# Context loads of the second attention: from SP's direct DMAs to POOL's indirect gathers

## The chip, the cores and the metric

The kernel runs on one core of a Trainium2 chip. The metric is the device time of one execution in microseconds (us). The five engines are TensorE (PE), VectorE (DVE), ScalarE (ACT), GpSimd (POOL) and SyncE (SP). Each executes its own program in order, and they meet at semaphores: an instruction can wait until a semaphore has reached a value, and raises one when it is done.

## The reference

Two Flamingo-style layers work on `x` of 32 batches x 128 tokens x 128 features, with a context of 32 x 77 x 128. Each layer adds a gated cross-attention and a gated mixture of experts:

```python
x = x + jnp.tanh(g_xattn[0]) * _L0_xattn_ref(_layernorm(x), ctx_1024, w_q, w_k, w_v)          # one head
x = x + jnp.tanh(g_ffn[0])   * _L0_ffn_ref(_layernorm(x), Wg, W1, b1, W2, b2)                 # 8 experts, 2 chosen
x = x + jnp.tanh(g_xattn[1]) * _L1_xattn_ref(_layernorm(x), ctx_1024, ctx_1024, mask, ...)    # 16 heads of 8
x = x + jnp.tanh(g_ffn[1])   * _L1_ffn_ref(_layernorm(x), W_gate_router, ...)                 # 8 experts and a shared one
```

The change touches the third line: its keys and values are products of the context with `wk1` and `wv1`.

## The kernel before, in words

The 32 batches are worked on in eight groups of four. There are four stages one after the other, one for each line of the reference: the first attention (names with `a_`), the first experts (`b_`), the second attention (`c_`), the second experts (`d_`). The whole `x` stays in SBUF as `x_all`. The order of each engine's work is written out by hand: each stage has a function for each engine (`pe_c`, `act_c`, `dve_c`, `pool_c`, `sp_c` for the second attention), and the functions of an engine run one after the other.

The context lies in HBM transposed, as `ctxT` with 128 rows (features) and 8 x 312 columns, 312 for a group (four batches of 77 keys and one column of padding). A group's context goes into one of the two halves of `ctxg`, by the group's parity. Both attentions read it from there: stage A loads all eight groups, and the second attention loads them again.

The second attention is a pipeline over groups. In step c, PE works on the scores of group m = c−1 while it prepares group a = c, finishes group t = c−2 and turns the normalised rows of group u = c−3. A step has sixteen slots (`for i in range(NQ)`). In slot 0 PE does `prepare(a, 0)`: it waits for the context of group a (`c_ctx`), and multiplies it with `wk1` into the keys (L1255). In slot 3 come the queries, in slot 6 `prepare_values` (L1266), which raises `v_ready` and is the last to read the group's half of `ctxg`. Scores (L1280, L1281) come in each odd slot, transposes of the probabilities (L1290) and the products with the values (L1305) in between. DVE takes maximum and shift of the scores (L1461, L1467), ACT the exponentials (L1407). Group 0 is prepared earlier, near the end of stage B.

SP's program in the second attention (`sp_c`) does five things for each group in this order: `load_context` (L1207, waits until the values of the group two before have read their half), `spread_keys` (L1212) and `place_keys` (L1223), which move the keys through HBM into the layout of the scores, `spread_queries` (L1228) and `place_queries` (L1237).

POOL's program (`pool_c`) first clears buffers (L1569 to L1577). Then, for each group t = c−2 in turn, it adds the projection's bias to `x_all` (`add_bias`, L1581), waits for DVE's moments of that group (L324, in slot 12 of the step), makes the inverse deviation (L332, L333) and normalises the group's rows (L348, L352). PE turns these rows in slot 1 of the next step (L362). In between stages A and B, POOL runs `pool_clear` (L1592), which waits for a point in stage B and clears the first key buffer (L1595). The main program of POOL is otherwise idle there.

The line that the change takes out of SP's program is

```python
sp.dma_start(ctxg[:, a.parity, :], ctxT[:, a.cols(GK)]).then_inc(c_ctx[a.parity], 16)
```

Of the kernel before, what the change touches and what calls it, by code (L numbers as in the profile page):

```python
# [25 lines left out]
BF16 = mybir.dt.bfloat16  # L26
F16 = mybir.dt.float16
U8 = mybir.dt.uint8
ALU = mybir.AluOpType
ACT = mybir.ActivationFunctionType  # L30
AX = mybir.AxisListType
# [5 lines left out]
NG = NB // TG  # L37
# [3 lines left out]
GK = TG * SK  # L41
# [69 lines left out]
def pipeline4(eng, step, drain=3):  # L111

    def groups(i, c):
        return [Group(i, c - k) if c - k >= 0 and (i is not None or c - k < NG) else None for k in range(4)]
    for c in range(4):
        step(*groups(None, c))
    with eng.Fori(0, (NG - 4) // 2) as i:
        step(*groups(i, 4))
        step(*groups(i, 5))
    for c in range(NG, NG + drain):  # L120
        step(*groups(None, c))
# [33 lines left out]
def flamingo_kernel(nc, x, ctxT, mask, gates, ident_in, rank_in, weights, wq0, wk0, wv0T,  # L155
# [5 lines left out]
    def sb(name, shape, dt=F32):  # L161
        return scope[0].enter_context(nc.sbuf_tensor(name, shape, dt))
# [7 lines left out]
    def sem(name):  # L170
        return ctx.enter_context(nc.semaphore(name))

    with ctx:
# [44 lines left out]
        eb1 = sb("eb1", [P, E])  # L218
        mask_u8 = sb("mask_u8", [P, S2], U8)
        mask_f = sb("mask_f", [P, SK])  # L220
# [4 lines left out]
        ctxg = sb("ctxg", [P, 2, GK])  # L225
# [49 lines left out]
        def wait_apart(eng, s, value):  # L275
# [7 lines left out]
            else:  # L283
                eng.tensor_tensor(spare_q[:], half_neg[0:1, 0:1], half_neg[0:1, 0:1], ALU.add)


        class LayerNorm:
# [39 lines left out]
            def pool_rstd(self, q, g):  # L327
# [3 lines left out]
                link = Link(q, self.pchain, g, 1)  # L331
                link(q.tensor_scalar(ve[:, p, :], m[:, p, :, 1], EPS, None, ALU.add))  # L332
                q.tensor_tensor(rs[:, p, :], ve[:, p, :], half_neg[:], ALU.pow).then_inc(self.rstd_ready, 1)  # L333

            def dve_norm(self, v, g):
# [3 lines left out]
                for t in range(TG):  # L339
                    ins = v.tensor_scalar(xo[:, p, t, :], x_all[:, g.tile(t), :], m[:, p, t, 0:1],  # L340
                                          rs[:, p, t:t + 1], ALU.subtract, ALU.mult)
                ins.then_inc(self.xn_ready, 1)

            def pool_norm(self, q, g):
# [3 lines left out]
                q.tensor_tensor(xo[:, p], x_all[:, g.tiles(), :],  # L348
                                m[:, p, :, 0:1].broadcast_to([P, TG, D]), ALU.subtract).then_inc(self.centred, 1)
                q.wait_ge(self.rstd_ready, g.at(1, 1))  # L350
                q.wait_ge(self.centred, g.at(1, 1))
                q.tensor_tensor(xo[:, p], xo[:, p], rs[:, p, :].unsqueeze(2).broadcast_to([P, TG, D]),  # L352
                                ALU.mult).then_inc(self.xn_ready, 1)

# [150 lines left out]
        a_k_ready, a_v_ready = sem("a_keys_ready"), sem("a_values_ready")  # L505
# [195 lines left out]
        class Route:  # L701
# [9 lines left out]
            def link(self, v, ins):  # L711
                Route.links += 1
                ins.then_inc(s_rchain, 1)
                v.wait_ge(s_rchain, Route.links)
# [130 lines left out]
        class ExpertPass:  # L845
# [24 lines left out]
            def before(self, eng, s, g, k, back):  # L870

                if g.i is None and self.n * g.c + k - back < 0:
                    return
                eng.wait_ge(s, g.at(self.n, k - back + 1))
# [277 lines left out]
        mx1 = sb("c_mx", [P, 2, 2 * HQ])  # L1152
        v4 = sb("c_v4", [S2, 2, TG, NH, 2 * VC])
        above = sb("c_above_b_buffers", [P, 1152])
        kb0 = sb("c_kb0", [P, NC4, HQ, TG, SK], F32R)
        kb1 = w_lo[:, s0:s0 + TG * NC4 * GK].rearrange("p (c j b k) -> p c j b k", c=NC4, j=HQ, b=TG)
        kb = (kb0[:], kb1)
        c_ctx = [sem("c_ctx_loaded0"), sem("c_ctx_loaded1")]
        u_ready, u_act, u_read = sem("c_prep_ready"), sem("c_prep_high"), sem("c_prep_read")
        v_ready, v_copied = sem("c_values_ready"), sem("c_values_copied")  # L1160
# [11 lines left out]
        def qhl(a):  # L1172
            return q_first if a.i is None and a.c == 0 else q_later

        def own_columns(p, r):
            o = v4[:, p].rearrange("s b (c r j) w -> s (b c) r j w", c=2, r=2, j=HQ)
            return o[:, :, r, :, r * VC:(r + 1) * VC]
# [22 lines left out]
            return route_buffers(HEAD1, above[:])  # L1200

        def sp_c(sp):
            def load_context(a):
                if a.i is None and a.c < 2:
                    sp.wait_ge(a_v_ready, NG)
                before(sp, v_ready, 1, a, 0, 2)
                sp.dma_start(ctxg[:, a.parity, :], ctxT[:, a.cols(GK)]).then_inc(c_ctx[a.parity], 16)  # L1207

            def spread_keys(a):
                p = a.parity  # L1210
                before(sp, u_read, NU, a, 0)
                sp.dma_start(k_dram[p], khl.bitcast(F32)).then_inc(k_spread[p], 16)  # L1212

            def place_keys(a):
                p = a.parity
                if a.i is None and a.c < 2:
                    sp.wait_ge(kb_zero, a.c + 1)
                sp.wait_ge(k_spread[p], a.pair(16, 16))
                for s, part in enumerate((0, 1, 0)):
                    for j in range(HQ):  # L1220
                        r = 32 * s + DH * j
                        src = k_dram[p, :, part, :].rearrange("(c j d) k -> j d c k", c=NC4, j=HQ)[j]
                        sp.dma_start(kb[p][r:r + DH, :, j, :, :].rearrange("d c b k -> d c (b k)").bitcast(F32), src).then_inc(qk_in[p], 16)  # L1223

            def spread_queries(a):
                p = a.parity
                before(sp, u_read, NU, a, 1)
                sp.dma_start(q_dram[p], qhl(a).bitcast(F32)).then_inc(q_spread[p], 16)  # L1228

            def place_queries(a):  # L1230
                p = a.parity
                sp.wait_ge(q_spread[p], a.pair(16, 16))
                if a.i is None and a.c == 0:
                    sp.wait_ge(xb.used, NG * E)
                for s, part in enumerate((0, 0, 1)):
                    src = q_dram[p, :, part, :].rearrange("(c r) t -> r c t", c=NC4)
                    sp.dma_start(qs[32 * s:32 * s + 32, p, :, :].bitcast(F32), src).then_inc(qk_in[p], 16)  # L1237

            def step(a, m, t, u):
                if a:  # L1240
                    load_context(a)
                    spread_keys(a)
                    place_keys(a)
                    spread_queries(a)
                    place_queries(a)
            pipeline4(sp, step)
        sp_parts.append(sp_c)

        def pe_c(pe, early_only=False):
# [316 lines left out]
        def pool_c(q_):  # L1566
            q_.wait_ge(xb.used, NG * E)
            q_.wait_ge(ln2.xn_ready, NG)
            q_.memset(v4[:], 0.0).then_inc(v_zero, 1)  # L1569
            q_.wait_ge(v_zero, 1)  # L1570
            for p in range(2):
                for r in range(2):
                    q_.memset(own_columns(p, r)[:, :, :, DH:VC], 1.0).then_inc(pv_zero, 1)
            q_.wait_ge(ln2.lo_done, NG)
            q_.wait_ge(s_m0e, 2)
            q_.wait_ge(q_spread[0], 16)
            q_.memset(kb[1].bitcast(F32), 0.0).then_inc(kb_zero, 1)  # L1577

            def add_bias(t):
                xt = x_all[:, t.tiles(), :]  # L1580
                q_.tensor_tensor(xt, xt, bo_all[:].unsqueeze(1).broadcast_to([P, TG, D]), ALU.add).then_inc(c_bias, 1)  # L1581

            def step(a, m, t, u):
                if t:
                    add_bias(t)
                    ln3.pool_rstd(q_, t)
                    ln3.pool_norm(q_, t)
            pipeline4(q_, step)
        pool_parts.append(pool_c)


        def pool_clear(q_):  # L1592

            q_.wait_ge(xb.scaled, E - 2)
            q_.memset(kb[0].bitcast(F32), 0.0).then_inc(kb_zero, 1)  # L1595

# [327 lines left out]
```

## Time and profile before

| | us |
|---|---|
| median of 3 runs | 712.69 (711.29 to 715.35) |
| profiled execution, first to last instruction (span) | 713.0 |
| PE busy | 636.3 (89%) |
| DVE busy | 541.7 (76%) |
| ACT busy | 428.6 (60%) |
| POOL busy | 119.0 (17%) |

No time of the profiled execution is listed apart from its span. Busy time is the union of an engine's instructions, without branches, semaphores and the issuing of DMAs. "PEclk" is the clock of TensorE that was granted, as a share of full speed. The DMA queues moved 29.38 MB in the span, at a mean of 41 GB/s. The context of both attentions was loaded by 16 DMAs of 156 KB each, eight for each attention.

### The profile page before, as it was taken

How to read it: one execution, taken by the hardware profiler on the slowest of the kernel's cores; microseconds unless marked ns; L12 is line 12 of the kernel's file. 1: busy time of each engine (PE TensorE's matmuls, PEld its weight loads, DVE VectorE, ACT ScalarE, POOL GpSimd, SP SyncE). 2: the span in 40 equal slices, each digit the busy share in tenths (PEclk: the TensorE clock that was granted, in tenths of full speed). 3: DMA queues.
4: the chain of work that ended last, by engine and by line, in shares of the span. 5: the costliest groups of instructions: out<-in, count | busy, mean ns of one | idle time of the engine just before them, and what ended most of it. 6: DMA issues, size and time to landing. Idle time of an engine off the chain costs nothing.

```text
span 713.0 us, 12515 instructions
## 1 busy us (share of the span) xinstructions
PE 636.3 (89%) x4078; PEld 499.7 (70%) x4078; DVE 541.7 (76%) x1235; ACT 428.6 (60%) x667; POOL 119.0 (17%) x143
## 2 busy tenths in 40 slices
PE   4766876999999999998599999999997799999996
PEld 3655664778778778776477767777765667788884
DVE  1666566889889879877578787787787569988885
ACT  3353331877777777775277776776775265555553
POOL 4756440110000000000500222022022100000000
PEclk9697655999999999999699999999999699999999
DMA  4422000000000000010244223323400000000000
GB/s 157 122 90 83 32 11 0 1 0 1 2 0 0 0 0 0 0 53 29 70 106 129 81 73 106 101 69 87 118 2 1 0 1 8 24 16 15 15 16 29
DMA packets 23708, 29.38 MB, mean 41 GB/s; under 512 B 3313, under 2 KB 17522, under 8 KB 23666
## 3 DMA queue, kind: packets, MB, share of 16 engines
q1 hardware_dynamic: 23666, 28.84, 14.0%
q8 instruction: 23, 0.38, 0.2%
q14 instruction: 19, 0.16, 0.1%
HBM read 19.99 MB, written 8.85 MB: 40 GB/s over the span
## 4 chain that ended last, share of the span: by engine, by line
PE 72%; DVE 15%; ACT 4%; issue 4%; POOL 2%; DMA 1%; SPq 0%; DVEq 0%; POOLq 0%; ACTq 0%
PE psum L414 13%; PE psum L416 13%; PE psum L415 13%; PE psum L1290 5%; PE psum L1305 3%; DVE c_mx L1461 3%; PE psum L1280 2%; DVE c_sm L1467 2%; PE psum L362 2%; PE psum L557 2%; PE psum L1281 2%; PE psum L957 2%; PE psum L1636 2%; PE psum L576 1%; PE psum L1330 1%
## 5 line engine op out<-in xcount | busy, mean ns | idle before, releaser
L414 PE MATMUL psum<-xh,w_hi 128*128 (+1 forms) x248 | 102.6, 414 | 0.4 <-ACT b_hr L1023 0.4
L1402 ACT ACTIVATE c_pt<-psum 77x512 f32<-77x512 f32 x128 | 74.7, 586 | 46.9 <-PE psum L1290 46.9
L415 PE MATMUL psum<-xl,w_hi 128*128 (+1 forms) x248 | 99.1, 400 | 0.0
L416 PE MATMUL psum<-xh,w_lo 128*128 (+1 forms) x248 | 98.9, 399 | 0.0
L1023 ACT ACTIVATE b_hr<-psum,b1s 128x512 f32<-128x512 f32 x128 | 80.8, 685 | 15.6 <-PE psum L416 15.5
L907 DVE TENSOR_TENSOR b_hl<-b_hs,b_hh 128x1024 fp32r<-128x1024 f32 x64 | 78.2, 1221 | 15.5 <-ACT b_hh L901 15.5
L1083 DVE TENSOR_TENSOR b_hs<-b_hr,psum 128x1024 f32<-128x1024 f32 x64 | 77.8, 1215 | 14.6 <-ACT b_hr L1023 13.0
L901 ACT ACTIVATE b_hh<-b_hs 128x1024 fp32r<-128x1024 f32 x64 | 67.9, 1061 | 33.2 <-PE psum L416 33.1
L1290 PE MATMUL psum<-ident,c_pf 128*77 128x128 f32 x512 | 74.8, 283 | 0.3 <-ACT c_pt L1402 0.3
L1290 PEld LDWEIGHTS psum<-ident,c_pf 128*77 128x77 f32 x512 | 58.3, 150 | 14.7 <-issue 10.2
L1461 DVE TENSOR_REDUCE c_mx<-psum 128x8 f32<-128x616 f32 x64 | 50.9, 795 | 18.9 <-PE psum L1281 18.5
L1407 ACT ACTIVATE c_pf<-c_sm,zero_col,exp_scale 128x616 f32<-128x616 f32 x64 | 57.4, 896 | 11.9 <-DVE c_sm L1467 11.7
L1467 DVE TENSOR_TENSOR c_sm<-psum,c_mx 128x616 f32<-128x616 f32 x64 | 51.2, 800 | 6.5
L414 PEld LDWEIGHTS psum<-xh,w_hi 128*128 128x128 f32 x248 | 47.8, 193 | 11.0 <-ACT b_hr L1023 0.9
L416 PEld LDWEIGHTS psum<-xh,w_lo 128*128 128x128 f32 x248 | 47.2, 190 | 11.5
L415 PEld LDWEIGHTS psum<-xl,w_hi 128*128 128x128 f32 x248 | 47.6, 192 | 9.4
L1693 ACT ACTIVATE d_hr<-psum 128x512 f32<-128x512 f32 x56 | 33.5, 598 | 33.2 <-PE psum L416 33.0
L1280 PE MATMUL psum<-mask_bf,ident_bf 128*128 128x312 bf16 x128 | 39.4, 314 | 15.2 <-DVE c_sm L1467 12.8
L901 ACT ACTIVATE d_hh<-d_hs 128x512 fp32r<-128x512 f32 x56 | 35.4, 632 | 29.0 <-DVE d_hs L1748 17.5
L414 PE MATMUL psum<-b_hh,w_hi 128*128 128x512 f32 x128 | 51.1, 399 | 0.9 <-DVE b_hl L907 0.9
L416 PE MATMUL psum<-b_hh,w_lo 128*128 128x512 f32 x128 | 50.6, 396 | 0.0
L415 PE MATMUL psum<-b_hl,w_hi 128*128 128x512 f32 x128 | 50.4, 394 | 0.0
(208 smaller groups left out, 1251.2 us busy)
## 6 DMA issues: line engine op xcount, KB each, us to landing
w_hi<-c_q_spread SPq DMA_DIRECT2D x24, 256.0 KB
stage<-in_weights SPq DMA_DIRECT2D x8, 576.0 KB, 4.0
c_q_spread<-w_hi SPq DMA_DIRECT2D x7, 512.0 KB, 3.1
ctxg<-in_ctxT SPq DMA_DIRECT2D x16, 156.0 KB, 4.3
c_k_spread<-w_lo SPq DMA_DIRECT2D x8, 312.0 KB, 2.2
x_all<-in_x SPq DMA_DIRECT2D x8, 256.0 KB, 2.9
out_dram<-x_all SPq DMA_DIRECT2D x8, 256.0 KB, 2.3
c_kb<-c_k_spread SPq DMA_DIRECT2D x48, 39.0 KB
```

Of the source, the lines that this page charges most:

```text
L414: pe.matmul(o, wh, h, start=start, stop=False)
L415: pe.matmul(o, wh, l, start=False, stop=False)
L416: return pe.matmul(o, wl, h, start=False, stop=stop)
L901: a_.activation(*self.high(q), ACT.Copy).then_inc(self.hi_done, 1)
L907: v.tensor_tensor(o, i0, i1, ALU.subtract).then_inc(self.lo_done, 1)
L1023: ins = a_.activation(Bb["hr"][:, q, c, :], Z[q][c], ACT.Relu, bias=b1s[:, e, c:c + 1])
L1083: v.tensor_tensor(Bb["hs"][:, q, :, :], Bb["hr"][:, q, :, :], SBC[q].unsqueeze(1).broadcast_to([P, HC, GT]), ALU.mult).then_inc(xb.scaled, 1)
L1290: ins = pe.transpose(bank[2 + q % 2][0:S2, j * P:(j + 1) * P], pf1[:, h % 2, (q % 2) * HQ + j, :], ident[:])
L1402: a_.activation(pt[:, q % NC4, :], bank[2 + q % 2][0:S2, :], ACT.Copy).then_inc(pt_done, 1)
L1407: a_.activation(pf1[:, h % 2, :, :], sm1[:, h % 2, :, :], ACT.Exp, bias=zero_col[:, 0:1], scale=exp_scale[:, 0:1]).then_inc(s1_exp, 1)
L1461: v.tensor_reduce(mm, s, AX.X, ALU.max).then_inc(s1_max, 1)
L1467: v.tensor_tensor(sm1[:, h % 2, :, :].rearrange("p (k j) s -> p k j s", k=2), s, mm.unsqueeze(3).broadcast_to([P, 2, HQ, S2]), ALU.subtrac ...
```

## The change

The eight context loads of the second attention leave SP's program. POOL issues them as indirect DMAs: for group g, partition p of `ctxg` gets row 8p+g of `ctxT` seen as 1,024 rows of 312 numbers. The row numbers lie in `ctx_rows`, eight columns at the end of the buffer `c_above_b_buffers`, and are made once with `iota`. The gathers of groups 0 and 1 stand in `pool_clear`, ahead of its wait; the gathers of groups 2 to 7 stand in POOL's loop, each ahead of the bias addition of the group two before. The semaphores that they wait for and raise are the ones of before. POOL's loop is written out for c = 0 to 9 in place of `pipeline4`.

```diff
+        ctx_rows = above[:, 1152 - NG:1152].bitcast(I32)
+        c_rows = sem("c_context_rows_numbered")
...
         def sp_c(sp):
-            def load_context(a):
-                if a.i is None and a.c < 2:
-                    sp.wait_ge(a_v_ready, NG)
-                before(sp, v_ready, 1, a, 0, 2)
-                sp.dma_start(ctxg[:, a.parity, :], ctxT[:, a.cols(GK)]).then_inc(c_ctx[a.parity], 16)
...
             def step(a, m, t, u):
                 if a:
-                    load_context(a)
                     spread_keys(a)
...
+            def load_context(g):
+                if g < 2:
+                    q_.wait_ge(a_v_ready, NG)
+                else:
+                    q_.wait_ge(v_ready, g - 1)
+                q_.indirect_dma_start(out=ctxg[:, g % 2, :], out_offset=None, in_=ctxT.rearrange("d (g k) -> (d g) k", g=NG),
+                                      in_offset=bass.IndirectOffsetOnAxis(ap=ctx_rows[:, g:g + 1], axis=0)).then_inc(c_ctx[g % 2], 16)
...
-            def step(a, m, t, u):
-                if t:
+            for c in range(NG + 2):
+                if 2 <= c < NG:
+                    load_context(c)
+                if c >= 2:
+                    t = Group(None, c - 2)
                     add_bias(t)
                     ln3.pool_rstd(q_, t)
                     ln3.pool_norm(q_, t)
-            pipeline4(q_, step)
...
         def pool_clear(q_):
+            q_.iota(ctx_rows, [[1, NG]], base=0, channel_multiplier=NG).then_inc(c_rows, 1)
+            q_.wait_ge(c_rows, 1)
+            for g in range(2):
+                q_.wait_ge(a_v_ready, NG)
+                q_.indirect_dma_start(out=ctxg[:, g, :], out_offset=None, in_=ctxT.rearrange("d (g k) -> (d g) k", g=NG),
+                                      in_offset=bass.IndirectOffsetOnAxis(ap=ctx_rows[:, g:g + 1], axis=0)).then_inc(c_ctx[g], 16)
             q_.wait_ge(xb.scaled, E - 2)
             q_.memset(kb[0].bitcast(F32), 0.0).then_inc(kb_zero, 1)
```

## Rows read from the trace of the kernel before

**Rows 1.** The page: busy time of PE, and the chain that ended last.
```profile
PE 636.3 (89%) x4078; PEld 499.7 (70%) x4078; DVE 541.7 (76%) x1235; ACT 428.6 (60%) x667; POOL 119.0 (17%) x143
...
PE 72%; DVE 15%; ACT 4%; issue 4%; POOL 2%; DMA 1%; SPq 0%; DVEq 0%; POOLq 0%; ACTq 0%
```
**Rows 2.** Windows, steps 2-4: length; busy us PE, PEld, DVE, ACT, POOL; clock; DMA.
```profile
371.80:395.20 23.40, 22.51 (x260) 17.14 (x259) 18.99 (x47) 17.32 (x29) 3.65 (x5) 1.00 0.37 99
395.20:420.10 24.90, 23.92 (x270) 18.54 (x269) 19.78 (x49) 18.35 (x31) 4.53 (x6) 1.00 0.33 92
420.10:445.40 25.30, 24.04 (x271) 18.59 (x270) 19.84 (x52) 18.26 (x31) 4.63 (x7) 1.00 0.32 92
```
**Rows 3.** PE timeline, step 4: start, us, line, operation, count [idle before, releaser].
```profile
420.21 0.69 PE L1255 MATMUL psum<-ctxg,wk 128*128 128x312 f32 x2
...
424.00 0.30 PE L1280 MATMUL psum<-mask_bf,ident_bf 128*128 128x312 bf16 x1
...
427.95 0.31 PE L1280 MATMUL psum<-mask_bf,ident_bf 128*128 128x312 bf16 x1 [0.23 <-DVE c_sm L1467]
```
**Rows 4.** The scores' first instruction, L1280: PE waited for (us, times).
```profile
  DVE c_sm L1467: 33.3, 55
  DVE xl L375: 2.6, 1
  ACT c_v L1396: 2.3, 1
  issue: 1.2, 6
```
**Rows 5.** SP's timeline in step 3; the landing of L1207's eight loads.
```profile
410.09 0.37 SPq L1207 DMA_DIRECT2D ctxg<-in_ctxT  x1
424.13 0.34 SPq L1212 DMA_DIRECT2D c_k_spread<-w_lo  x1
...
DMA to landing us min/median/max: 2.2/4.5/5.5
```
**Rows 6.** All waits of PE, 395 to 520 us (total, times, longest).
```profile
PE psum L1280 <- DVE c_sm L1467: 5.9, 14, 0.6
```
**Rows 7.** DMA issues: the context load of 85-95 us, alone; x.
```profile
ctxg<-in_ctxT SPq DMA_DIRECT2D x1, 156.0 KB, 2.2
...
x_all<-in_x SPq DMA_DIRECT2D x8, 256.0 KB, 2.9
```
**Rows 8.** POOL's timeline around the places of the first three gathers.
```profile
140.20 4.28 POOL L1595 MEMSET c_kb<- 128x4992 f32 x1 [30.28 <-DVE b_hs L1083]
...
345.51 4.25 POOL L1577 MEMSET w_lo<- 128x4992 f32 x1
```
**Rows 9.** The keys product, L1255: shortest, median and longest, first and last start.
```profile
L1255 PE MATMUL psum<-ctxg,wk x16: 426/428/727, 305.3 to 496.2; 128*128 128x312 f32 x16
```
**Rows 10.** Timeline of POOL and PE as steps 3 and 4 begin.
```profile
393.83 1.04 POOL L352 TENSOR_TENSOR xn<-xn,rstd 128x512 f32<-128x512 f32 x1
...
395.29 0.69 PE L1255 MATMUL psum<-ctxg,wk 128*128 128x312 f32 x2
...
418.75 1.04 POOL L352 TENSOR_TENSOR xn<-xn,rstd 128x512 f32<-128x512 f32 x1
419.75 1.27 POOL L1581 TENSOR_TENSOR x_all<-x_all,bo_all 128x512 f32 x1
```
**Rows 11.** POOL's groups: the power on 128x4 (count, total us, mean ns).
```profile
L333 POOL TENSOR_TENSOR rstd<-vpe,half_neg 128x4 f32<-128x4 f32 x32 | 33.2, 1037 | 2.7
```
**Rows 12.** Busy time and clock from stage B's end into step 1.
```profile
328.70:330.80 2.10, 0.43 (x3) 0.03 (x1) 2.10 (x6) 1.14 (x2) 0.19 (x1) 1.00 0.00 0
330.80:339.30 8.50, 6.83 (x34) 4.82 (x34) 4.79 (x6) 2.26 (x3) 0.00 (x0) 1.00 0.11 36
339.30:346.10 6.80, 0.67 (x5) 0.42 (x4) 3.45 (x14) 1.28 (x3) 4.11 (x8) 0.87 0.44 94
346.10:358.60 12.50, 10.91 (x53) 7.70 (x54) 7.07 (x10) 5.12 (x8) 4.89 (x2) 0.52 0.18 52
```

More of the change, by code:

```diff
@@ L28 @@
 U8 = mybir.dt.uint8
+I32 = mybir.dt.int32
 ALU = mybir.AluOpType
```

## The prediction

> **What bounds the kernel now.** I read the page first: PE is busy for 89% of the span and has 72% of the chain that ended last, DMA 1% [rows 1]. A share over all stages says little of the second attention, so next came the windows of its steps. One step is the time from one keys product on PE (L1255) to the next; steps 3 to 7 are alike, and the first two of them, shown there, take 24.9 and 25.3 us, with PE busy for 23.92 and 24.04 at the full granted clock [rows 2]. The timeline of PE at the front of such a step shows why this place is sensitive: from the keys product of group 4 at 420.21 PE goes on without a gap through transposes, scores, the router's products and the next query product, until a first wait of 0.23 us at 427.95 [rows 3]. PE executes in order, so whatever holds it at 420.21 shifts all of that, and with it DVE and ACT, which live on what PE makes there.
>
> Two rows say what the context loads cost before. The scores (L1280), the first instruction that needs what SP places, waited for DVE and ACT only, never for a transfer [rows 4]. And the load of the next context was issued at 410.09, right behind the queries' placing, ten us ahead of its product at 420.21 [rows 3, 5]; the list of waits of PE in steps 3 to 7 has one line, the scores waiting for the shift [rows 6]. So before, the context is wholly hidden.
>
> **What the change removes.** Eight issues on SP of about 0.37 us each and their 156 KB each, behind the queries' placing [rows 5]. Nothing on SP's side waits for that time, and the transfers that lose a competitor are not waited for [rows 4]. I cost this at nothing. If the placing of keys and queries were what scores wait for, it would be worth the slowing that the load itself suffers there, a landing of 4.5 us in place of 2.2 [rows 5, 7], but the rows exclude that.
>
> **What it adds where nothing waits.** The row numbers (one small POOL instruction) and the gathers of groups 0 and 1 come in POOL's part between the two stages, where POOL stood idle for 30.28 us before its memset [rows 8]; group 0 is wanted at 305.3 [rows 9]. The gather of group 2 comes after the memset that begins at 345.51 and takes 4.25 [rows 8], at about 349.8, some 22 us ahead of 371.8, where step 2 begins [rows 2]. The bias addition behind each gather starts a gather later; its reader, the residual on DVE, comes near the ninth of the sixteen slots of a step, more than ten us on. All of this is hidden; without that cover each gather would cost what the next part gives it.
>
> **What it moves into the path.** From group 3 on, POOL's loop puts the gather of group c behind the normalisation of group c−3. That normalisation needs DVE's moments of slot 12 of step c−1, and ends just before step c begins. For group 4: L352 starts at 418.75 and takes 1.04, so POOL is free at 419.79, where it now starts the bias addition [rows 10]; PE starts the keys product at 420.21, its weights about 0.1 earlier. For group 3 POOL is free at 394.87 and PE starts at 395.29 [rows 10]. So the gather has a head start of 0.4 us, less the weights' 0.1: I take 0.3. Its semaphore wait, for values of the group before, was met long ago. Five groups (3 to 7) meet this; groups 0 to 2 don't.
>
> From POOL free to context landed are two terms. **POOL's own work** for 128 rows of 1,248 bytes is not in this trace. Below, it could be nothing beside the transfer; above, 4.25 us, the longest thing POOL does here, a memset of 128x4992 [rows 8]. The nearest row is POOL's short slow instruction on one small row per partition, the power at 1.04 us [rows 11]: I take 1.04. **The landing**: the one context load that met a quiet queue landed 2.2 us after its issue; loads of x, larger by half, took 2.9; contended context loads went up to 5.5 [rows 5, 7]. At 420 the queue is quiet: SP's next issue after the context is at 424.13 [rows 5], and it waits for DVE work behind the stalled product. I take 2.5, above 2.2 because the rows are fetched one by one. Together 3.55, after 0.3 of head start a stall of 3.3 us with rounding. Bounds: 2.2 − 0.3 = 1.9, and 4.25 + 2.9 − 0.3 = 6.85.
>
> Does the stall come back? PE waits for the shift 14 times in steps 3 to 7, for 5.9 us, 1.2 us a step [rows 6], but each of these waits follows scores that PE itself made a few us earlier, so they move with PE. The first is 0.23 us and comes 7.7 us later, after scores of 424.00 [rows 3]. I credit nothing. Sum: 5 x 3.3 = 16.5 us.
>
> The Trainium skill (DMA: Bandwidth & Descriptors, section "Anatomy of one DMA — SWDGE (gpsimd) path") gives a DMA that GpSimd issues 2.0 us fixed, plus its bytes over 436e3 per us. That is an estimate of 2.37 us for this load, a stall of 2.1, and a sum of 10.4 us in place of 16.5. No run here shows a DMA issued from POOL.
>
> **The clock after a stall.** PE's granted clock stayed at 1.00 over a stretch of 2.1 us in which PE was busy for 0.43. It stayed at 1.00 for 8.5 us more, was 0.87 over 6.8 us in which PE was busy for 0.67, and then 0.52 for 12.5 us although PE was busy for 10.91 of these [rows 12]; 0.5 is the lower of the two levels, 1.2 GHz. The keys product takes 428 ns at the upper level and 727 at the lower [rows 9], so a stretch at the lower level loses 41% of itself at most: 5.1 us for one of 12.5. The stall here is 3.3 us with a busy PE on both sides, between those two cases: bounds 0 and 5.1 us. I take a fall after half the stalls, for half as long: 0.5 x 6.25 x 0.41 = 1.3 us a stall, 6.5 us in all.
>
> Total: 16.5 + 6.5 = 23.0 us, on the span of 713.0 us: **736 us**. The span is 0.3 us above the median of the runs, 712.69, so the sum carries over.
>
> **The rivals.**
> Clock kept: the stalls come but PE's clock doesn't fall, as after the 2.1 us stretch. 713.0 + 16.5 = 729.5 us. For it: a busy PE before and after. Against it: the stall is longer than any that was passed in rows 12 without a fall soon after.
>
> Quick gather: POOL's work runs beside the transfer and the landing is the quiet 2.2 us, so the stall is 1.9, and short enough for the clock: 713.0 + 9.5 = 722.5 us. For it: the landing of 2.2 on a quiet queue [rows 7]. Against it: POOL must first read 128 row numbers.
>
> By the Trainium skill's figure (DMA: Bandwidth & Descriptors, the same section) the time would lie near this case, at 713.0 + 10.4 = 723.4 us; no trace here bears on it yet.
>
> Slow clock: each stall is followed by a stretch like that of rows 12. 713.0 + 16.5 + 5 x 5.1 = 755 us. For it: 3.3 us is most of what went before that fall. Against it: PE has a backlog of work after the stall, where the row had a stage's start.
>
> Slow gather: POOL takes 4.25 us to prepare 128 rows. Stall 4.25 + 2.5 − 0.3 = 6.45; 713.0 + 32.3 + 6.5 = 752 us. The rows don't exclude it; nothing in them is like it.
>
> Not slower: the stall is taken out of the waits for the shift. Its place is the scores of slots 3 to 15 of the same step, its price the 1.2 us a step of rows 6: DVE and ACT clear their arrears while PE stands, and PE finds the shift done. It decides below a stall of 1.2 us, that is a landing within 1.5 us of POOL's being free, then 712.7 us, or a little under. Against it: the shortest landing is 2.2, and the first of these waits is 0.23 us [rows 3].
>
> **How the numbers follow.** Forecast 0.42, clock kept 0.18, quick gather 0.12, slow clock 0.12, slow gather 0.09, not slower 0.07. The range runs from 722, just below the quick gather, to 757, just above the slow clock; outside are the not slower case and the far ends of the slow ones, some 0.15. Half a percent, about what a measurement of this kernel can tell from no change, is 3.6 us: every case but the last is slower by more, so slower 0.93; the last gives 0.05 to the same and 0.02 to faster.
>
> **What would show it.** In the changed trace: a POOL gather between L352 and the bias addition in each step from group 3; the keys products of groups 3 to 7, and no others, with some 3.3 us of idle time before them that ends on a DMA of the context; steps 3 to 7 near 29.8 us in place of 25.2; the same length as before up to 395; the granted clock below 1 in part of these steps. The prediction is wrong if the keys product doesn't wait, if the steps grow by less than 1.5 us, or if the time is added elsewhere, as in the first stages or ahead of the last group.

## The result and the profile after

The changed kernel takes 740.86 us (median of 4 runs, 733.64 to 743.92), the kernel before 713.15 us beside it: a ratio of 1.0358, with a 95% interval of 1.0307 to 1.0408. A second measurement of the same two kernels (e7 below) gave 736.67 against 716.74 us, a ratio of 1.0304 (1.0270 to 1.0338). The change makes the kernel slower by 3.0 to 3.6%, about 20 to 28 us. The forecast was 736 us, 23 us over the kernel before.

The chain that ended last, from the page of the changed kernel; it answers to the second line of [rows 1]:

```profile
PE 69%; DVE 14%; issue 5%; POOL 4%; ACT 4%; DMA 2%; DVEq 0%; SPq 0%; POOLq 0%; ACTq 0%
```

DMA and POOL, 1% and 2% before, are now 2% and 4%: in the second attention, from step 3 on, the chain now passes through POOL's normalisation and a transfer, where it passed through PE, DVE and ACT before. Which transfer, the keys product tells. The line has moved from L1255 to L1251; this is what PE waited for ahead of it (us, times; products and weight loads are counted apart, though two of the weight loads stand in the same stalls as the products):

```profile
L1251 PE MATMUL psum<-ctxg,wk x16: 426/516/887, 307.6 to 519.9; 128*128 128x312 f32 x16
...
  DMA ctxg<-in_ctxT,c_above_b_buffers: 19.4, 7
```

Before, there was no such line. The products themselves have a median of 516 ns in place of 428 [rows 9]. That is not the clock alone: behind a stall the two products of a group take 0.76 or 0.79 us together, in place of 0.69, also where the granted clock is 1.00 (e3 below). But those of groups 4 and 5 took 1.41 and 1.38 us, at a clock of 0.50, as the window of group 4's shows (columns as in [rows 2]):

```profile
429.77:431.18 1.41, 1.41 (x3) 0.96 (x4) 0.00 (x0) 0.00 (x0) 0.00 (x0) 0.50 0.00 0
```

The timelines of POOL and then PE show one place, the beginning of step 4; they answer to [rows 3, 10]:

```profile
425.51 1.04 POOL L353 TENSOR_TENSOR xn<-xn,rstd 128x512 f32<-128x512 f32 x1
426.72 1.11 POOL L1580 DMA_INDIRECT ctxg<-in_ctxT,c_above_b_buffers  x1 [0.16 <-issue]
427.86 1.27 POOL L1585 TENSOR_TENSOR x_all<-x_all,bo_all 128x512 f32<-128x512 f32 x1
```

```profile
426.45 0.66 PE L1286 MATMUL psum<-ident,c_pf 128*77 128x128 f32 x4
429.77 1.41 PE L1251 MATMUL psum<-ctxg,wk 128*128 128x312 f32 x2 [2.67 <-DMA ctxg<-in_ctxT,c_above_b_buffers]
430.98 1.06 PE L1286 MATMUL psum<-ident,c_pf 128*77 128x128 f32 x4
```

POOL ends the normalisation at 426.55, begins the gather 0.16 us later (0.17 in the other steps), and spends 1.11 us on it. PE has long issued its transposes and stands for 2.67 us. The chain of waits has the same stretch as one piece, from the gather's start to its landing:

```profile
426.72 3.02 DMA ctxg<-in_ctxT,c_above_b_buffers
```

The idle time ahead of the product is 2.71, 2.67, 2.73, 2.70 and 2.73 us for groups 3 to 7, and there is none for groups 0 to 2 that ends on the gather. The waits of PE from 395 to 545 us are two lines, where [rows 6] has one:

```profile
PE psum L1251 <- DMA ctxg<-in_ctxT,c_above_b_buffers: 13.5, 5, 2.7
PE psum L1276 <- DVE c_sm L1463: 5.9, 14, 0.6
```

The second line is that of before to the digit, 5.9 us in 14 waits: the stalls have taken nothing out of the waits for the shift. Last, the windows of steps 2 to 6, of which the last ends with group 7's product:

```profile
374.10:400.40 26.30, 22.70 (x260) 17.15 (x258) 20.10 (x49) 18.81 (x31) 5.71 (x6) 1.00 0.33 88
400.40:429.80 29.40, 25.75 (x269) 19.73 (x269) 19.79 (x49) 18.38 (x31) 5.72 (x6) 0.92 0.29 78
429.80:460.60 30.80, 26.83 (x268) 20.29 (x269) 19.85 (x52) 18.46 (x31) 5.73 (x6) 0.89 0.25 75
460.60:491.30 30.70, 26.74 (x268) 20.30 (x268) 19.85 (x52) 18.38 (x31) 5.72 (x6) 0.91 0.28 76
491.30:519.60 28.30, 24.29 (x269) 18.64 (x269) 19.85 (x52) 18.47 (x31) 5.73 (x6) 1.00 0.28 80
```

From product to product these are 26.25, 29.40, 30.85, 30.68 and 28.30 us; before they were 23.40, 24.92, 25.28, 25.17 and 25.30. Growth: 2.85, 4.48, 5.57, 5.51 and 3.00 us. The two at a clock of 1.00 grew by 2.9 us on average; the three with 0.89 to 0.92 by 1.6 to 2.7 us more. In these three, PE is busy for 25.75 to 26.83 us with the same number of instructions that took 24 before: the clock fell for a part of them.

The profiled executions differ by 26.5 us (spans of 739.5 and 713.0). It adds up as: five stalls of 2.9 us, 14.6; the clock in the steps 1.6 + 2.6 + 2.6 + 0.1, and 1.6 more after group 7's product, where the granted clock is 0.72 over six us and was 1.00 before, 8.5; 2.3 us ahead of the second attention (the first keys product starts at 307.56 in place of 305.31); 1.2 us at the end. The last two are looked at below.

### The profile page after: what moved, and what is told of

Its sections match the earlier page's. It is cut to its first block, busy times and chain, and to the rows that moved or that the text cites. A ratio compares the mean times of both kernels' runs of the same rounds, so it can differ in the third digit from the quotient of the medians.

```text
span 739.5 us, 12486 instructions
## 1 busy us (share of the span) xinstructions
PE 650.3 (88%) x4078; PEld 509.4 (69%) x4078; DVE 542.5 (73%) x1235; ACT 429.4 (58%) x667; POOL 127.9 (17%) x148
## 4 chain that ended last, share of the span: by engine, by line
PE 69%; DVE 14%; issue 5%; POOL 4%; ACT 4%; DMA 2%; DVEq 0%; SPq 0%; POOLq 0%; ACTq 0%
PE psum L415 13%; PE psum L416 12%; PE psum L417 12%; PE psum L1286 4%; PE psum L363 3%; DVE c_mx L1457 3%; PE psum L1301 2%; DMA ctxg<-in_ctxT,c_above_b_buffers 2%; PE psum L558 2%; DVE c_sm L1463 2%; PE psum L1276 2%; PE psum L958 2%; PE psum L1648 2%; PE psum L601 2%; PE psum L1277 2%
## 5 line engine op out<-in xcount | busy, mean ns | idle before, releaser
L333 POOL TENSOR_SCALAR vpe<-mv 128x4 f32<-128x4 f32 x32 | 7.6, 237 | 259.3 <-DVE mv L325 194.8
```

## The experiments

**One step earlier (e1).** The theory: what costs is the place behind the normalisation. The rival: POOL's issuing of loads costs wherever it stands. The edit moves the gathers of groups 3 to 7 one turn of POOL's loop ahead:

```diff
-                if 2 <= c < NG:
-                    load_context(c)
+                for g in ((2, 3) if c == 2 else (c + 1,)):
+                    if 2 < c + 1 and 2 <= g < NG:
+                        load_context(g)
```

> Theory (place): the cost comes from where the gathers of groups 3 to 7 stand, behind the normalisation that ends as the step begins. Each of these gathers now stands one turn of POOL's loop earlier (group c+1 in place of group c), so it lands some 20 us ahead of its keys product. Expected: no idle time ahead of the keys products of groups 3 to 7, steps 3 to 7 near 25.2 us again, granted clock 1.00 in them, total 711 to 716 us, the same as before. Rival (path): loads issued by POOL cost in themselves, through POOL's time or through contention with DVE, wherever they stand: then the total stays above 725 us.

Measured: 716.37 against 714.86 us, a ratio of 1.0011 (0.9988 to 1.0035); the median is just above the range given, as the kernel before was itself 1.7 us up in this measurement. All eight gathers are still POOL's, with a median of 1.11 us each for those in the loop. The steps from product to product are 23.39, 24.92, 25.28, 25.18 and 25.29 us, those of before within 0.01. All waits of PE from 395 to 530 us in this kernel:

```profile
PE psum L1276 <- DVE c_sm L1463: 6.7, 16, 0.6
```

The window of step 4 of this kernel is, but for POOL, nearly the third line of [rows 2] again, at a clock of 1.00:

```profile
426.50:451.80 25.30, 24.04 (x270) 18.59 (x269) 19.87 (x53) 18.26 (x31) 5.81 (x7) 1.00 0.31 92
```

The rival is out: POOL's work, the indirect form and any meeting with DVE cost nothing that can be measured once the gathers are early. It also holds the row numbers and the two gathers between the stages as in the changed kernel, so these are hidden, as forecast.

**The same lateness on SP (e3).** The kernel before, with SP's direct load of groups 3 to 7 held back to the point at which POOL issues the gather (SP's loop is written out, so that the wait has a constant):

```diff
                 before(sp, v_ready, 1, a, 0, 2)
+                if a.c >= 3:
+                    sp.wait_ge(ln3.xn_ready, a.c - 2)
                 sp.dma_start(ctxg[:, a.parity, :], ctxT[:, a.cols(GK)]).then_inc(c_ctx[a.parity], 16)
```

> The kernel before, with SP's direct loads of groups 3 to 7 waiting for the normalisation of the group three before (the point at which POOL issues the gathers), and SP's loop written out. Theory (place): these loads are late too, by their landing of 2.2 us on a quiet queue less the head start of 0.4 us: a stall near 1.9 to 2.1 us in each of five steps, 10 us, and 0 to 9 us of lower clock behind them: 722 to 733 us. Rival (path): without POOL and the gather there is nothing to pay, the total is that of before, below 717 us.

Measured: 727.40 against 714.86 us, a ratio of 1.0168 (1.0127 to 1.0209). The beginning of step 4 in the timelines of POOL, SP and PE:

```profile
417.50 1.04 POOL L352 TENSOR_TENSOR xn<-xn,rstd 128x512 f32<-128x512 f32 x1
...
418.61 0.35 SPq L1209 DMA_DIRECT2D ctxg<-in_ctxT  x1
...
420.89 0.79 PE L1258 MATMUL psum<-ctxg,wk 128*128 128x312 f32 x2 [1.77 <-DMA ctxg<-in_ctxT]
```

SP issues as POOL ends, and PE waits for the rest of the landing. The stalls are 1.77 to 1.95 us, the steps grow by 2.0 to 2.2 us, 10.4 in all, and in the profiled execution the clock stayed at 1.00 in all five steps. That execution was the shortest of the five measured, 722.3 us against 727 to 728; whether the clock fell in the other four isn't shown. So the load is late whoever issues it. About half of the changed kernel's loss comes with the place alone.

**A direct DMA on POOL (e2).** The changed kernel with a plain DMA at the same places:

```diff
-                q_.indirect_dma_start(out=ctxg[:, g % 2, :], out_offset=None, in_=ctxT.rearrange("d (g k) -> (d g) k", g=NG), ...
+                q_.dma_start(ctxg[:, g % 2, :], ctxT[:, g * GK:(g + 1) * GK]).then_inc(c_ctx[g % 2], 16)
```

> The changed kernel, with direct DMAs in place of the indirect gathers for groups 2 to 7, at the same places on POOL. Theory (place): what counts is the time from POOL's being free to the landing; reading the row numbers is a small part of POOL's 1.11 us, so the stall stays at 2.4 to 2.9 us and the total at 732 to 742 us. Rival (row numbers): the indirect form is what makes the load late: POOL's part falls below 0.3 us, the stall below 2 us, total below 728 us.

Measured: 733.28 against 714.86 us, a ratio of 1.0248 (1.0206 to 1.0290). POOL spends 0.62 us in place of 1.11, and the stalls are 1.97 to 2.08 us. The total lies in the theory's range, but the stall is below it. The clock fell after four of the five stalls, for some 1.6 us each, which makes up the total. Both readings have a part, the place the larger one. The three forms side by side, each from the DMA issues of a window around the beginning of step 4 (bytes as listed, us from issue to landing); first SP's direct load of e3, then POOL's direct one of e2, then the changed kernel's gather:

```profile
ctxg<-in_ctxT SPq DMA_DIRECT2D x1, 156.0 KB, 2.2
```

```profile
ctxg<-in_ctxT POOLq DMA_DIRECT2D x1, 156.0 KB, 2.6
```

```profile
ctxg<-in_ctxT,c_above_b_buffers POOLq DMA_INDIRECT x1, 3.0
```

The stalls follow: about 1.85, 2.0 and 2.7 us. Of the changed kernel's stall, 1.85 us belong to the place, 0.15 to POOL's direct issue, and 0.7 to the indirect form (0.4 of landing, 0.17 of delay before it starts, and a little between).

**PE kept busy in the stall (e4, e8).** The steps grow by more than the stall only where the granted clock is below 1. To tell the clock from a slow recovery of the pipeline, nine products of 128 columns stand ahead of PE's wait, some 2 us of work that the keys product then overwrites:

```diff
+                    if a.i is not None or a.c >= 3:
+                        for _ in range(9):
+                            pe.matmul(o[:, 0:P], ident[:], wk1[:], start=True, stop=True)
                     pe.wait_ge(c_ctx[a.parity], a.pair(16, 16))
```

> The changed kernel, with nine extra products of 128 columns on PE ahead of its wait for the context in groups 3 to 7 (their result is overwritten by the keys product), about 2.2 us of work in a wait of 2.7 us. Theory (clock): about 9 us of the loss is the lower granted clock after the stalls. PE is then kept at work, so the clock stays at 1.00 through steps 3 to 7, the keys products start when they started relative to the gather, and the total falls to 727 to 732 us. Rival (backlog): what goes beyond the stalls is the pipeline's own recovery and has nothing to do with the clock: total 737 to 743 us.

Measured: 733.02 against 714.86 us, a ratio of 1.0247 (1.0194 to 1.0300). The windows of steps 3 and 4:

```profile
397.60:425.40 27.80, 26.18 (x286) 20.60 (x286) 19.77 (x49) 18.38 (x31) 5.72 (x6) 1.00 0.31 83
425.40:453.70 28.30, 26.34 (x287) 20.70 (x287) 19.84 (x52) 18.46 (x31) 5.73 (x6) 1.00 0.29 83
```

The clock stays at 1.00, 0.62 to 0.70 us of idle time is left, and the five steps grow by 2.86, 2.93, 2.96, 2.99 and 2.88 us: the stall, five times, and nothing behind it. That settles what the growth beyond the stall is. The total is just above the range expected (727 to 732) and below the rival's (737 to 743). By the times the two kernels lay 1.1% apart, which is 8 us, but in separate measurements. So both ran again side by side.

> The changed kernel once more, on the same chip as the next run, so that the two can be compared. Theory (clock): 24 to 29 us over the kernel before, and 7 to 10 us over the next run. Rival (backlog): not more than 3 us over the next run.

> The changed kernel with nine extra products on PE ahead of its wait in groups 3 to 7, as in e4. Theory (clock): the five stalls without their clock, 5 x 2.9 = 15 us, and up to 3 us of clock elsewhere: 15 to 19 us over the kernel before. Rival (backlog): as the changed kernel, 24 to 29 us.

Measured: 736.67 us (ratio 1.0304, 1.0270 to 1.0338) and 733.52 us (1.0243, 1.0207 to 1.0279), against 716.74. The changed kernel was 20 us over the kernel before, less than expected, and only 3 us over its busy twin (4 us by the ratios): nearer to the rival's limit of 3 than to the theory's 7. The two intervals are each 0.35% wide on either side, some 2.5 us, so the difference alone says little. The trace of e7 says more: the clock fell after the stalls of groups 3, 5 and 7, and each time by the smaller amount. The windows of steps 3 to 6:

```profile
399.30:428.70 29.40, 25.77 (x269) 19.77 (x269) 19.79 (x49) 18.39 (x31) 5.72 (x6) 0.94 0.31 78
428.70:456.90 28.20, 24.23 (x268) 18.57 (x269) 19.86 (x52) 18.48 (x31) 5.73 (x6) 1.00 0.30 82
456.90:486.60 29.70, 25.74 (x268) 19.61 (x268) 19.86 (x52) 18.39 (x31) 5.72 (x6) 0.94 0.27 78
486.60:515.00 28.40, 24.31 (x269) 18.65 (x269) 19.86 (x52) 18.47 (x31) 5.74 (x6) 1.00 0.29 80
```

The steps at 1.00 grew by 3.0, those at 0.94 by 4.5. So one execution of the program loses 3 us to the clock in these four steps, another 6.9 (1.6 + 2.6 + 2.6 + 0.1). In the trace of e8, as in that of e4, the clock stays at 1.00 in all five steps, which grow by 2.8 to 3.0 us. But the busy twin pays elsewhere: in both its traces a projection (L1330 of before) two steps after the last gather comes 1.7 us later, counted from group 7's keys product, than before. This is the clock, too, at a place where it did not fall before. The windows from 36 to 42 us after that product, first of before and then of e4:

```profile
531.96:537.96 6.00, 6.00 (x73) 4.99 (x71) 4.60 (x12) 3.83 (x8) 0.00 (x0) 1.00 0.00 0
```

```profile
545.99:551.99 6.00, 6.00 (x52) 5.07 (x52) 3.21 (x10) 4.04 (x7) 0.00 (x0) 0.79 0.00 0
```

Why it falls there isn't shown. What e4 and e8 settle is the growth of the five steps; the totals alone would leave the clock's part between 3 and 8 us.

**The gather 2.2 us earlier (e5) and 1.27 us later (e6).** Two doses of the head start. In e5 the gather of the next group stands between the inverse deviation and the normalisation:

```diff
                     ln3.pool_rstd(q_, t)
+                    if c + 1 < NG:
+                        load_context(c + 1)
                     ln3.pool_norm(q_, t)
```

> The changed kernel with the gather of group c+1 between the inverse deviation and the two normalising instructions of group c-2, that is 2.2 us earlier on POOL than in the changed kernel. Theory (head start): the stall is the gather's landing less the head start and nothing else, so it shrinks from 2.7 us to 0.4 to 0.6 us, the step grows by 0.6 to 0.8 us, the clock stays at 1.00, and the normalised rows, 1.3 us later, are still in time for PE's transposes: 3 to 4 us in all, 0.3 to 0.6% over the kernel before. Rival (order of POOL): a delayed normalisation makes PE wait for the rows in place of the context, and the total stays 1.5% or more above the kernel before.

Measured: 721.23 against 716.76 us, a ratio of 1.0070 (1.0040 to 1.0100). The wait for the context, from 395 to 530 us:

```profile
PE psum L1251 <- DMA ctxg<-in_ctxT,c_above_b_buffers: 2.8, 5, 0.6
```

Stalls of 0.49 to 0.62 us; the steps grow by 0.74 to 0.87 us, 4.0 us in all, at a clock that stays up throughout; PE doesn't wait for the rows. In e6 the bias addition comes first:

```diff
-                if 2 <= c < NG:
-                    load_context(c)
                 if c >= 2:
                     t = Group(None, c - 2)
                     add_bias(t)
+                if 2 <= c < NG:
+                    load_context(c)
+                if c >= 2:
```

> The changed kernel with the bias addition ahead of the gather, which comes 1.27 us later on POOL. Theory (head start): the stall grows one for one, from 2.7 to 4.0 us, so without any clock term the five steps cost 5 x 4.2 = 21 us. If the clock falls after each of these longer stalls, by what the changed kernel lost after its longest falls (2.6 us), 13 us more: 746 to 751 us against 714.9 for the kernel before. Rival (the clock's loss doesn't grow with the stall): 8.5 us as in the changed kernel, 742 to 745 us. Rival (absorbed): part of a longer stall is taken out of later waits of the step: below 741 us.

Measured: 745.52 against 716.76 us, a ratio of 1.0401 (1.0356 to 1.0446). The wait, from 395 to 545 us:

```profile
PE psum L1251 <- DMA ctxg<-in_ctxT,c_above_b_buffers: 19.8, 5, 4.0
```

19.8 us in place of 13.5, that is 1.26 more in each of five: the stall grows one for one. But the clock's part does not grow as the theory had it. It fell after each of the five stalls, as supposed, but took 1.6 to 3.0 us each in place of 2.6. The steps grew by 4.0, 5.7, 5.8, 7.1 and 6.5 us; less the stall's 4.1 and with 1.7 after the last product, the clock took some 10 us in place of 8.5. The total, 28.8 us over the kernel before, is what the second reading expected (27 to 30), and below the first (31 to 36), though the interval of the ratio, 25.5 to 32.0 us, reaches into that.

## Why the prediction was right, and where it was off

**The mechanism and the place.** The five gathers from group 3 on are late, each by its landing less a head start, and the earlier three are not: shown by the trace after, and by e1, where the same gathers one turn earlier cost nothing. What was costed at nothing (SP's relief, the gathers between the stages, the later bias addition) cost nothing in e1.

**The stall.** Forecast 3.3 us, measured 2.7 of idle time and 2.9 of step. The two terms of its sum were 1.04 for POOL and 2.5 for the landing, 3.55 from POOL free to landed. Measured: 0.17 until the gather starts, and 3.02 from there to the landing, 3.2. Less the head start of 0.3 that is the 2.9 by which the steps grew. The idle time is 0.2 shorter, as it counts from the modelled end of the transposes, and without a stall the keys product starts before that end. POOL's own 1.11 us is close to the row that was taken for it, the power. The mis-sized piece is that the two were added in full: from the end of POOL's work to the landing it is 1.9 us, not 2.5. Five stalls are 14.6 us where the forecast had 16.5.

By the Trainium skill (DMA: Bandwidth & Descriptors, section "Anatomy of one DMA — SWDGE (gpsimd) path") the load was estimated at 2.37 us. Here POOL's direct form took 2.6 from issue to landing and its indirect form 3.0, so the measurements are above the page's fit, and the sum by it (10.4 us) falls short of the 14.6 measured.

**No absorption.** The stalls were credited with nothing coming back. The waits for the shift are 5.9 us in 14, before and after, and in e4 the steps grow by 2.86 to 2.99 us. With that the case of not slower is out. Quick gather (a stall of 1.9 us, measured 2.7) and slow gather (POOL held for 4.25 us, measured 1.11) are out by the trace after.

**The clock.** Forecast 6.5 us, 1.3 a stall: a fall after half the stalls, half as long as the stretch of [rows 12]. Measured in two traces of the changed kernel: falls after four stalls of five and 8.5 us, then after three of five and 4.7 us (1.5, 1.5 and 1.7). That these extra microseconds are the clock's is shown by e4. The rival that the clock would be kept (729.5 us) failed; slow clock (755) did too, since a fall in the middle of a busy stage cost 1.5 to 2.7 us and not 5.1.

**What was luck.** The two terms came to 14.6 and 8.5 us in the first trace, 23.1 together, where the forecast had 16.5 and 6.5, 23.0. One was 1.9 us too large and the other 2.0 too small. In the second trace the clock took 4.7. That the sum fits so closely is chance; and the profiled execution was 26.5 us longer, with 3.5 us that no term of the sum foresaw (below).

**Missed: the length up to 395 us.** The prediction expected no difference ahead of step 3, and named time added in the first stages as a sign of its being wrong. The profiled execution was 2.3 us longer there, of 26.5. All of it lies ahead of the first keys product, in the first attention: up to about 90 us PE was busy for 65.33 us where it had been busy for 60.44 up to 88, with 284 and 285 products. The first gather starts only at 112.5. Other traces of this study have that product at 302.0 (e3), 304.7 (e4) and 311.7 (e1, whose profiled execution was the longest of its twelve, 6.3 us over that of before, with the same steps). So it wanders by ten microseconds from one trace to the next, in kernels with and without the early gathers; what makes it wander was not tried. The 1.2 us at the end, which e4, e7 and e8 have too, lie in the last ten us: the granted clock there is 0.78 and then 0.50, five us each, where it was 1.00 and 0.66 before. Why it falls earlier isn't shown.

## What to carry to other kernels

A load is hidden by where its issue stands in its engine's program, not by how early its own condition is met: the gather's semaphore had been satisfied for a step, but POOL reached it only after work that ends as the reader starts. Before a transfer is moved to an idle engine, read when that engine comes past the new place and compare it with the reader's first use. Where PE is the bottleneck, price a stall on it at its full length plus what the clock may take after it, here 0 to 3.0 us each for stalls of 2 us and more, and look for the place one turn of the loop earlier, which here made the same change free.

## What the runs showed of the hardware that was not expected

An indirect DMA of 128 rows of 1,248 bytes held POOL for 1.11 us, a direct one of the same bytes for 0.62; landings from issue were 3.0 and 2.6 us, against 2.2 us for SP's direct load on an equally quiet queue. The indirect one also starts 0.17 us after the instruction ahead of it; the direct one starts as that instruction ends.

PE's clock fell after short stalls in a stage that is otherwise busy for 95% of its time: after all 5 stalls of 3.9 to 4.0 us (e6), after 7 of 10 stalls of 2.7 to 2.8 us in two traces of the same kernel, after 4 of 5 stalls of 2.0 us (e2, where the steps that begin with them took 1.6 us more), after none of 1.8 to 1.95 us in the trace of e3 and none of 0.5 to 0.7 us in e4, e5 and e8. The traces of e2, e3 and e6 are one execution each. The same program varies: 8.5 and 4.7 us in two traces of the changed kernel.
